# A planned two-block kernel: idle matmuls moved, a planned length shortened, the planner's leads replaced

## The chip, the cores and the metric

The kernel runs on one core of a Trainium2 chip. The metric is the device time of one execution in microseconds (us). The core has five engines that run their own instruction streams and meet through semaphores: PE (matrix multiply), DVE (vector), ACT (scalar functions), POOL and SP (here only DMA issue). PE's clock has two levels, 1.2 and 2.4 GHz; the profile gives the granted clock as a share of the higher one.

## The reference

The input is 8 images of 128 channels and 16 x 16 positions (2048 tokens). Three blocks follow each other:

```python
x = x + conv1x1(attention(group_norm(x)))        # one head, 256 positions of an image, channels 128
t = to_tokens(x)
t = t + attn(layer_norm(t))                      # 8 heads of 16, over the 256 positions of an image
t = t + ffn(layer_norm(t))                       # 8 experts of 512, the best 2 of each token, gated
out = from_tokens(t)

def ffn(x):
    topv, topi = top_k(x @ Wg, 2); w = softmax(topv)
    return sum(w_e * ((silu(x @ W[e]) * (x @ V[e])) @ W2[e]) for e in the two experts of a token)
```

## The kernel before

The images are taken in four pairs (NP = 4, pairs 0 to 3). Each pair passes through lists of stages: **conv** (norm, normhi, q, k, v, S0, S1, R0, R1, T0, T1, AV, proj, then the first layer norm with mean1, var1, root1, diag1, bc1), **pre** (the projections q0 to k3 and v of the second attention), **score** (S0 to S15: the scores of a head and an image, their maximum and exponential; R: the division by the sum), **turn** (T0 to T15: the transposes of the probabilities), **mix** (AV, Wo), **post** (second layer norm, the gate, the rank of each token within its expert, the tables of slots). Two more lists hold the expert weights' splits into a high and a low half (**weights**, W0 to W4) and DVE's preparation of the second attention's weights (**prepare**, Z0 to Z4). Products are made in three matmuls of such halves.

No engine's order is written by hand for this part. A function plan(), run on the host when the kernel is built, holds for each stage and engine a length in us (SCORE, TURN and their like, from line 30) and what it waits for. It then places one stage after another: among the stages that are ready it takes the one with the smallest begin minus LEADS[list][pair]. The order so found is each engine's instruction order; the lengths have no other effect. KEEP_UP (line 111) gives, by pair and stage name, a number of idle matmuls (a constant times itself, 128 x 512 in bf16, into the stage's own bank, overwritten at once) that PE runs ahead of that stage and ahead of its wait; plan() counts 0.226 us for each. The key is the pair and the name alone, so the convolution's T0 and the attention's T0 of a pair read one entry, and an entry of the last lines replaces an earlier one of the same key.

Behind the planned part PE waits for rows_ready (line 1433: DVE has laid out which tile of 128 rows belongs to which expert), runs 2 idle matmuls, waits for the last slot table, and turns the slots of the tiles with one matmul (line 1436). DVE makes out_row and in_row of it (L1198, L1199), then splits the weights of the last three experts (L1159, L1162), then takes the low half of the first tile (L1206). POOL gathers the tiles' tokens by in_row. PE runs 14 and 2 idle matmuls and the first transpose, and then the loop over 39 tiles (L1259 to L1261 gate and linear products, L1478 transposes, L1487 and L1489 down products). At the end the tokens' two rows are added and stored.

Lines of the prediction's steps: L944 to L965 are prepare (L950 and L953 the first half of a weight, L957 the second, L960 to L965 Z4), L985 the low half of the convolution's q and k, L1266 the idle matmuls, L1384 a score pair on PE (four matmuls), L1347 a T stage on PE, L802 its copy on ACT, L1353 the mean, L1319 the convolution's T stages, L1426 the eight matmuls of a slot table, L1436 the slot matmul.

Of the kernel before, what the change touches and what calls it, by code (L numbers as in the profile page):

```python
# [12 lines left out]
NP = BATCH // PAIR  # L13
# [11 lines left out]
UNITS = PAIR * HEADS  # L25
# [32 lines left out]
for _u in range(UNITS):  # L58


    SCORE[f"S{_u}"] = ((dict(dve=0.59, act=0.9), [(f"S{_u - 1}", "pe")]) if _u % 2 else
                       (dict(pe=0.55, dve=0.59, act=0.9), []))
    SCORE[f"R{_u}"] = (dict(dve=0.09, pool=1), [(f"S{_u}", "act")])
    TURN[f"T{_u}"] = (dict(pe=0.7, act=0.48), [(f"R{_u}", "pool")])
for _k in range(GROUPS):
# [9 lines left out]
for _k in range(2):  # L75
# [37 lines left out]
           (0, "q1"): 4, (1, "var1"): 2,  # L113
           (NP - 2, "table"): 9, (NP - 1, "mean2"): 9, (NP - 1, "var2"): 4, (NP - 1, "gate"): 2,
           (NP - 1, "rank"): 14, (NP - 1, "table"): 22,
           **{(_p, f"T{_u}"): 2 if _p == NP - 1 else 1 for _p in range(NP) for _u in range(UNITS)},
           **{(NP - 1, f"S{_u}"): 1 for _u in range(UNITS)}}

LEADS = dict(post=(0.585, 0.084, 0.11, 0.808), weights=(0.0, 0.0, 0.0, -0.885), prepare=(-1.659, 0.0, 0.0, 0.0), mix=(3.105, 0.68, 0.234, 0.2),
             turn=(2.88, 0.769, 0.286, 0.362), score=(3.033, 0.689, 0.461, 0.355), pre=(3.191, 0.796, 0.68, 0.177), conv=(-0.39, 2.89, 3.123, 0.522))

# [36 lines left out]
def plan():  # L162
# [72 lines left out]
    while any(queues.values()):  # L235
        best = None
        for (engine, name), queue in queues.items():
            if queue and all(x in done for x in queue[0][2]):
# [5 lines left out]
                if engine == "pe":  # L244
# [5 lines left out]
                    begin = max(begin, taken[-1][0])  # L250
                rank = (begin - LEADS[name][key[1]], key[1])
                if best is None or rank < best[0]:
# [16 lines left out]
def build(nc, x, gn_w, gn_b, wq0, bq0, wk0, bk0, wv0, bv0, wp0, bp0,  # L269
# [4 lines left out]
    with ctx:  # L274
# [193 lines left out]
        slots_bank = next(b for n, b in enumerate(bank) if n not in (BANKS["post", NP - 1, "table"], BANKS["post", NP - 1, "xrows"]))  # L468
# [48 lines left out]
        def stages(engine, l0, l1):  # L517

            for _, who, name, p, s in PLAN:
                if who == engine:  # L520
                    (l0 if name in ("weights", "prepare") or (name == "conv" and s in CONV) else l1)(p, s)
# [732 lines left out]
        def _(pe):  # L1254
# [8 lines left out]
            def keep_up(o, count):  # L1263

                for _ in range(count):
                    m.matmul(o[:], idle_x[:, 0:128], idle_x[:], start=True, stop=True)  # L1266
# [163 lines left out]
            stages("pe", l0, l1)  # L1430


            pe.wait_ge(rows_ready, 1)
            keep_up(slots_bank, 2)
            pe.wait_ge(l1_table, NP)
# [11 lines left out]
            weights = {}  # L1447
# [85 lines left out]
```

## Time and profile before

| | |
|---|---|
| runs | 407.57, 409.33, 410.17 us; median 409.33 |
| profiled execution | 407.12 us, span 405.4 us from first to last instruction |
| busy, share of the span | PE 85%, DVE 77%, ACT 59%, POOL 52% |
| granted PE clock, mean | 0.950 |
| idle matmuls (L1266) | 72.0 us busy on PE |

"PEld" is PE's weight load, which runs beside the matmuls. A chain is followed back from the last instruction to what released each step; "issue" is time in which nothing the profile shows was waited for. Times in the rows count from the start of the span. A matmul's shown length contains its passage through the pipeline, so the starts of matmuls in a row are closer than their lengths.

### The profile page before, as it was taken

To read this page: it belongs to the slowest core of one execution; us is meant where nothing else is said; L and a number is where in the kernel's file an instruction comes from. 1 tells how busy PE (TensorE), PEld (TensorE's weight loads), DVE (VectorE), ACT (ScalarE), POOL (GpSimd) and SP (SyncE) were. 2 spreads that over 40 slices of the span, in tenths; PEclk is the share of its full clock that TensorE was granted. 3 is DMA by queue.
4 is the path that set the end of the run, shared out by engine and by line. 5 is a ranking of instruction groups with operands and counts; after the bars stand their busy time and mean duration, and the time that the engine had idled before them with its cause. 6 is when DMAs were issued, how large, how long until landed. Compare 5 with 4: busy or idle time off the path is not lost.

```text
span 405.4 us, 7423 instructions
## 1 busy us (share of the span) xinstructions
PE 344.4 (85%) x2246; PEld 255.8 (63%) x2269; DVE 310.4 (77%) x848; ACT 238.9 (59%) x631; POOL 212.1 (52%) x233
## 2 busy tenths in 40 slices
PE   6668798978898899988999779489999999999914
PEld 2244566756576676665666545248888888888712
DVE  3685577876699996687978886977888888888716
ACT  1143268889677889968888744415454545454413
POOL 6041333586235666745674560663777777776320
PEclk9698989999999999999999999779999999999965
DMA  4100000000000000006000339000111111110035
GB/s 137 29 5 2 0 2 1 2 1 0 2 0 27 2 1 2 2 0 182 2 2 1 105 92 321 4 26 25 45 47 45 43 44 40 43 34 28 13 120 193
DMA packets 19447, 16.90 MB, mean 42 GB/s; under 512 B 4778, under 2 KB 16306, under 8 KB 19408
## 3 DMA queue, kind: packets, MB, share of 16 engines
q1 hardware_dynamic: 16912, 12.21, 10.0%
q0 software_dynamic: 2496, 4.21, 3.7%
q8 instruction: 20, 0.33, 0.3%
q14 instruction: 19, 0.16, 0.1%
HBM read 12.66 MB, written 4.65 MB: 43 GB/s over the span
## 4 chain that ended last, share of the span: by engine, by line
PE 41%; DVE 30%; ACT 12%; issue 5%; POOL 5%; SPq 4%; DMA 2%; ACTq 0%; POOLq 0%; DVEq 0%
PE bank L1259 7%; PE bank L1487 6%; PE bank L1261 6%; PE bank L1260 6%; ACT p L792 5%; DVE nmax L1074 4%; PE bank L1478 4%; PE bank L1266 3%; DVE wf L1063 3%; PE bank L1489 2%; DVE wf L1159 2%; POOL p L684 2%; SPq L551 2%; ACT pt L802 1%; DVE rs L892 1%
## 5 line engine op out<-in xcount | busy, mean ns | idle before, releaser
L684 POOL TENSOR_TENSOR p<-p,rinv 128x512 f32<-128x512 f32 x64 | 66.6, 1041 | 67.0 <-DVE rinv L1080 66.9
L1266 PE MATMUL bank<-idle_x 128*128 128x512 bf16 x223 | 72.0, 426 | 4.1 <-POOL idle_x L604 1.4
L792 ACT ACTIVATE p<-bank,nmax 128x256 f32<-128x256 f32 x128 | 60.5, 487 | 14.1 <-DVE nmax L1074 13.6
L701 POOL DMA_INDIRECT ys_dram<-diag,out_row x39 | 39.4, 1011 | 30.1 <-PE bank L1444 19.6
L694 POOL DMA_INDIRECT ln<-xs_dram,in_row x39 | 40.9, 1049 | 18.8 <-issue 11.3
L853 ACT ACTIVATE p<-bank 128x512 f32<-128x512 f32 x39 | 23.3, 598 | 41.5 <-PE bank L1261 41.5
L1266 PEld LDWEIGHTS bank<-idle_x 128*128 128x128 bf16 x246 | 24.8, 109 | 30.9 <-issue 15.0
L1074 DVE TENSOR_REDUCE nmax<-bank 128x2 f32<-128x512 f32 x64 | 43.0, 671 | 0.0
L1347 PE MATMUL bank<-ident,p 128*128 128x128 f32 x256 | 39.0, 275 | 4.1 <-POOL p L684 2.8
L1213 DVE SCALAR_TENSOR_TENSOR p<-p,bank 128x512 f32<-128x512 f32 x39 | 26.8, 687 | 20.3 <-ACT p L853 20.3
L802 ACT COPY pt<-bank 128x512 f32<-128x512 f32 x64 | 37.2, 603 | 3.8 <-PE bank L1347 3.6
L1347 PEld LDWEIGHTS bank<-ident,p 128*128 128x128 f32 x256 | 31.1, 141 | 12.3 <-POOL p L684 6.4
L1259 PE MATMUL bank<-wf,neg_hi 128*128 x78 | 32.9, 422 | 1.9 <-DVE neg_hi L1206 1.8
L1260 PE MATMUL bank<-wf,neg_hi 128*128 x78 | 30.9, 396 | 0.0
L1261 PE MATMUL bank<-wf,neg_hi 128*128 x78 | 30.8, 395 | 0.0
L792 ACT ACTIVATION_READ_ACCUMULATOR p<-bank,nmax 128x1 f32 x128 | 27.5, 215 | 0.0
L1063 DVE SCALAR_TENSOR_TENSOR wf<-bank,bqk,neg_hi 128x512 fp32r<-128x512 f32 x32 | 23.2, 744 | 2.0 <-ACT neg_hi L782 1.7
L1080 DVE RECIPROCAL rinv<-sum 128x2 f32<-128x2 f32 x64 | 10.3, 161 | 18.3 <-ACT p L792 17.9
L1487 PE MATMUL bank<-wf,t_hi 128*128 x80 | 21.1, 340 | 0.7 <-DVE diag L1235 0.7
L846 ACT CAST neg_hi<-bank 128x128 fp32r<-128x128 f32 x39 | 10.4, 266 | 19.0 <-PE bank L1444 19.0
L1487 PE MATMUL bank<-wf,o_hi 128*128 x76 | 20.2, 342 | 0.5 <-DVE diag L1235 0.5
L1397 PE MATMUL bank<-pt,v_pad 128*32 128x256 f32 x256 | 17.1, 384 | 2.8 <-ACT pt L802 1.7
(270 smaller groups left out, 943.1 us busy)
## 6 DMA issues: line engine op xcount, KB each, us to landing
pt<-ys_dram SPq DMA_DIRECT2D x4, 512.0 KB, 5.4
stream<-in_x SPq DMA_DIRECT2D x4, 256.0 KB, 3.3
xs_dram<-w_raw SPq DMA_DIRECT2D x4, 256.0 KB, 3.2
p<-in_L_ffn_W SPq DMA_DIRECT2D x4, 256.0 KB, 5.4
pt<-in_L_ffn_W SPq DMA_DIRECT2D x4, 256.0 KB, 5.0
out<-stream SPq DMA_DIRECT2D x4, 256.0 KB, 2.2
xc<-in_L_ffn_W SPq DMA_DIRECT2D x3, 256.0 KB, 3.0
sq<-in_L_ffn_V SPq DMA_DIRECT2D x3, 256.0 KB, 3.3
```

The source lines that it names most:

```text
L684: g.tensor_tensor(out=p1[:, u % P_BUFS], in0=p1[:, u % P_BUFS], op=ALU.mult, in1=rinv1[:, u, :].unsqueeze(2).to_broadcast([128, KT, HW])). ...
L694: g.indirect_dma_start(x_tok[:, n % XBUFS], None, xs_dram, bass.IndirectOffsetOnAxis(ap=in_row[:, n:n + 1], axis=0), bounds_check=TOK - 1, ...
L701: g.indirect_dma_start(ys_dram, bass.IndirectOffsetOnAxis(ap=out_row[:, n:n + 1], axis=0), y_tok[:, n % XBUFS], None, bounds_check=ROWS - ...
L792: a.activation(p1[:, u % P_BUFS, q], sc[:, q], ACT.Exp, bias=nmax1[:, u, q:q + 1], accum_out=sum1[:, u, q:q + 1]).then_inc(l1_exp, 1)
L802: a.copy(pt1[:, k % 2, :, j, :], bank_of(p, s)[:].rearrange("p (k q) -> p k q", k=KT)).then_inc(l1_pt, 1)
L1074: v.tensor_reduce(nmax1[:, u], bank_of(p, s)[:].rearrange("p (q k) -> p q k", q=KT), AX.X, ALU.max, negate=True).then_inc(l1_max, 1)
L1259: m.matmul(out_, l_hi, r_hi, start=start, stop=False)
L1260: m.matmul(out_, l_hi, r_lo, start=False, stop=False)
L1261: return m.matmul(out_, l_lo, r_hi, start=False, stop=stop)
L1266: m.matmul(o[:], idle_x[:, 0:128], idle_x[:], start=True, stop=True)
L1347: i = m.transpose(o[:, at:at + 128], p1[:, u % P_BUFS, q, k * 128:(k + 1) * 128], ident[:])
L1487: m.matmul(y_bank[:, 0:2 * C], f_hi[n % 2][:, at], w[:, c].rearrange("p w d -> p (w d)"), start=c == 0, stop=False)
```

## The change

A score pair is planned with 0.3 us on PE instead of 0.55. The dict of idle matmuls has entries for the T stages of pair 3 alone (2 each, as before); those of pairs 0 to 2 are left out. All numbers of LEADS are others. Behind the planned part, ahead of the wait for rows_ready, PE runs 18 idle matmuls.

```diff
     SCORE[f"S{_u}"] = ((dict(dve=0.59, act=0.9), [(f"S{_u - 1}", "pe")]) if _u % 2 else
-                       (dict(pe=0.55, dve=0.59, act=0.9), []))
+                       (dict(pe=0.3, dve=0.59, act=0.9), []))
...
            (NP - 1, "rank"): 14, (NP - 1, "table"): 22,
-           **{(_p, f"T{_u}"): 2 if _p == NP - 1 else 1 for _p in range(NP) for _u in range(UNITS)},
+           **{(NP - 1, f"T{_u}"): 2 for _u in range(UNITS)},
            **{(NP - 1, f"S{_u}"): 1 for _u in range(UNITS)}}
...
-LEADS = dict(post=(0.585, 0.084, 0.11, 0.808), weights=(0.0, 0.0, 0.0, -0.885), prepare=(-1.659, 0.0, 0.0, 0.0), mix=(3.105, 0.68, 0.234, 0.2),
-             turn=(2.88, 0.769, 0.286, 0.362), score=(3.033, 0.689, 0.461, 0.355), pre=(3.191, 0.796, 0.68, 0.177), conv=(-0.39, 2.89, 3.123, 0.522))
+LEADS = dict(post=(0.554, 0.187, 0.199, 1.351), weights=(0.0, 0.0, 0.0, -0.325), prepare=(54.778, 0.0, 0.0, 0.0), mix=(4.528, 0.854, 0.234, 0.33),
+             turn=(4.505, 0.689, 0.328, 0.533), score=(4.437, 0.848, 0.563, 0.562), pre=(4.794, 4.353, 0.672, 0.471), conv=(-62.487, 4.431, 4.453, 0.592))
...
             stages("pe", l0, l1)
 
 
+            keep_up(slots_bank, 18)
             pe.wait_ge(rows_ready, 1)
             keep_up(slots_bank, 2)
             pe.wait_ge(l1_table, NP)
```

The first entry of the dict of idle matmuls, which both kernels have, is `(0, "T0"): 9`.

## Rows read from the trace of the kernel before

**Rows 1.** Page, the chain that ended last, shares by engine.
```profile
PE 41%; DVE 30%; ACT 12%; issue 5%; POOL 5%; SPq 4%; DMA 2%; ACTq 0%; POOLq 0%; DVEq 0%
```
**Rows 2.** Windows: stretch, length, busy PE, PEld, DVE, ACT, POOL; clock, DMA share, GB/s.
```profile
60.00:240.00 180.00, 157.95 (x1187) 114.08 (x1205) 147.69 (x431) 148.55 (x436) 104.79 (x109) 1.00 0.07 20
```
**Rows 3.** Timeline of DVE: start, us, line, operation, out<-in, [idle before].
```profile
21.46 0.23 DVE L950 TENSOR_SCALAR bqk_masked<-bqk,mask_q 128x4 f32<-128x4 f32 x1
...
22.25 0.90 DVE L957 TENSOR_TENSOR wqk_lo<-w_raw,wqk_hi 128x128 fp32r<-128x128 f32 x4
23.07 1.40 DVE L985 SCALAR_TENSOR_TENSOR wf<-bank,cols,wf 128x512 fp32r<-128x512 f32 x2
...
38.07 0.22 DVE L960 CAST wv_hi<-w_raw 128x128 fp32r<-128x128 f32 x1
...
38.73 0.42 DVE L965 TENSOR_TENSOR wo_lo<-wo_pad,wo_hi 128x256 fp32r<-128x256 f32 x1
```
**Rows 4.** Chain of the first 70 us: start, us on the chain, what.
```profile
23.15 1.33 DVE wf L985 x2
```
**Rows 5.** Timeline of PE, 23 to 30 us.
```profile
23.87 0.27 PE L1261 MATMUL bank<-w0T_hi,wf 128*128 128x128 f32 x1
...
29.52 0.66 PE L1319 MATMUL bank<-ident,p 128*128 128x128 f32 x4 [3.29 <-POOL p L650]
```
**Rows 6.** Windows of 1 us, PE alone: busy time, then granted clock.
```profile
30.00:31.00 1.00, 1.00 (x5) 0.52 0.00 0
...
33.00:34.00 1.00, 1.00 (x7) 0.77 0.00 0
...
258.00:259.00 1.00, 0.00 (x0) 0.87 0.00 0
...
268.00:269.00 1.00, 0.78 (x3) 0.51 0.02 4
```
**Rows 7.** Timeline of PE, 63 to 70 us.
```profile
63.44 0.50 PE L1384 MATMUL bank<-wf 64*128 64x256 f32 x4
63.87 0.50 PE L1259 MATMUL bank<-wf,wqk_hi 128*128 128x512 f32 x1
...
67.97 0.38 PE L1266 MATMUL bank<-idle_x 128*128 128x512 bf16 x1
68.18 0.60 PE L1347 MATMUL bank<-ident,p 128*128 128x128 f32 x4
69.79 0.47 PE L1353 MATMUL bank<-t_hi,inv_c 128*128 128x512 f32 x1 [1.01 <-POOL t_lo L658]
```
**Rows 8.** Chain, 60 to 195 us: ACT's copies, then idle matmuls, first and last of four.
```profile
70.48 0.96 ACT pt L802 x2
...
148.91 0.21 PE bank L1266
...
170.60 0.32 PE bank L1266
```
**Rows 9.** Timeline of PE, 250 to 264 us.
```profile
250.41 4.92 PE L1266 MATMUL bank<-idle_x 128*128 128x512 bf16 x22
...
259.84 1.09 PE L1426 MATMUL bank<-o_hi,neg_hi 128*128 128x128 f32 x4 [4.51 <-POOL o_lo L679]
...
260.73 1.05 PE L1426 MATMUL bank<-o_lo,neg_hi 128*128 128x128 f32 x4
...
262.98 1.03 PE L1266 MATMUL bank<-idle_x 128*128 128x512 bf16 x2 [1.20 <-DVE row_of_tile L1191]
```
**Rows 10.** Chain, 264 to 271 us.
```profile
264.02 0.29 PE bank L1436 x2
...
264.33 0.21 DVE out_row L1198
...
269.56 0.60 DVE wf L1162
...
270.68 0.50 PE bank L1259
```

## The prediction

> **What bounds the kernel now.** I read four views in this order. First the chain that ended last, for the whole span: its time lies on PE, DVE and ACT in turn, no engine has half of it [rows 1]. Then the busy times of the long middle, from 60 to 240 us, in which the planned order of convolution and attention stages runs: PE 157.95 us of 180, ACT 148.55, DVE 147.69, so three engines are nearly alike, and each idles for between an eighth and a fifth of the time [rows 2]. Such a stretch is set by the order in which the engines hand work to each other. Third, the two ends of the planned part, by timeline and chain: at about 23 us DVE alone is on the chain [rows 3, 4], and from 250 to 271 us the chain goes through the last tables, the slot matmul and DVE's weight splits [rows 9, 10]. Last the granted clock, microsecond by microsecond, around the waits of PE [rows 6]. The expert loop behind 271 us is not touched by the diff: I leave its length as it is.
>
> **The change, part by part.**
>
> *The dict of idle matmuls.* Before, every T stage of pairs 0 to 2 had one idle matmul ahead of it, and that comprehension also overwrote the literal entry 9 at (0, "T0"). Both kinds of T stage, that of the convolution (T0, T1 of a pair) and that of the attention (T0 to T15), look up the same keys. So before there are 3 x (16 + 2) = 54 such matmuls; after, the 9 comes back and is emitted twice, in front of the convolution's T0 of pair 0 and in front of the attention's T0 of pair 0: 18. The "leaving out" is thus 52 matmuls gone and 16 put on.
>
> *The matmuls that go.* 49 of the 52 lie in the middle stretch (47 attention T, 2 of pair 2's convolution). In a stream at full clock one takes (4.92 - 0.38) / 21 = 0.216 us [rows 9], with 0.38 the length of a single one [rows 7]; 49 of them are 10.6 us of PE's queue. But the chain runs through idle matmuls of these pairs at four places only, 0.21 to 0.32 us each, 0.97 us together (first and last in [rows 8]). So the gain is at least 1.0 us if nothing else moves and at most 10.6 us if PE alone set the pace. I take 2.0, near the chain's own price, as ACT and DVE are hardly less busy than PE [rows 2]. By matmul busy time PE is the fullest engine here, 88% against 83% and 82%; its weight loads take 114.08 us, 63%. The Trainium skill, "Perfetto Trace Analysis", section "Identifying the Most-Contended Engine", says that matmul busy time is a poor measure for TensorE because its instructions are pipelined, and that LDWEIGHTS busy share is the better one. By the first reading the 10.6 us would come back whole and the sum below would be -3.7; by the page's, PE has the most room of the three, only the matmuls on the chain count, and the sum would be +5.9.
>
> *The 9 ahead of the convolution's T0 of pair 0.* They are issued before PE waits for the probabilities, where PE now idles 3.29 us [rows 5]. Nine at 0.216 are 1.9 us, at half clock 3.9; the wait hides them or nearly. They could save something: after this wait the clock is down from 30 to about 33.5 us [rows 6] while PE is on the path. Bounds -1.3 us (a clock kept up) and +0.6 us (nine at half clock, past the 3.29). I take 0.
>
> *The 9 ahead of the attention's T0 of pair 0*, 8 more than before, 8 x 0.216 = 1.7 us. T1 ends at 68.78 (68.18 + 0.60); behind it in PE's queue is the mean of pair 1, which waits for POOL until 69.79, so 1.0 us is hidden and 0.7 us pushes that mean [rows 7]. ACT's copies of the two T stages start at 70.48 [rows 8], late enough not to feel it. Bounds 0 and 1.7; I take +0.7.
>
> *The lead of prepare, from -1.659 to 54.778, and that of the convolution for pair 0, from -0.39 to -62.487.* The planner takes the ready stage with the smallest begin minus lead, so as soon as normhi of pair 0 has run on DVE, all five prepare steps Z0 to Z4 outrank every stage of pair 0's convolution. Today only Z0 and Z1 stand ahead of q; Z2, Z3 and Z4 fill waits of DVE further down. Z2 is Z0's masked bias and four copies again, 21.46 to 22.25, 0.79 us; Z3 is Z1 again, 22.25 to the next start at 23.07, 0.82 us; Z4 runs from 38.07 to 39.15, 1.08 us [rows 3]. Sum 2.7 us. What is queued behind on DVE is the low half of q and k, and the chain goes straight through it [rows 4]; PE has finished q, k and v by 24.1 [rows 5] and waits. Nothing hides these 2.7 us, and nothing is refunded, as the places that the three steps leave were waits. Bounds +1.5 (a part hidden behind ACT's high halves) and +4.0 (copies that meet POOL's work, and a clock that falls in the longer wait).
>
> *18 idle matmuls behind the last table, ahead of the wait for rows_ready.* Their place in PE's queue decides. The table of pair 3 starts at 259.84, after 4.5 us without a matmul, and its eight end at about 261.78 [rows 9]; the clock fell to half (1.2 GHz) at about 258.7 [rows 6]. Today PE then waits for DVE, runs two idle matmuls from 262.98 (0.43 us each) and starts the slot matmul at 264.02 [rows 9, 10]. With the change it is not free to start it: 18 + 2 matmuls stand in front. All at half clock: 261.78 + 20 x 0.43 = 270.4, 6.4 us late. All at full clock, with the table's 1.94 us halved and done at 260.8: 265.1, 1.1 us late. Between them: the clock came back 4.0 us after PE began without a break at 29.52, and 6.0 us after 262.98 [rows 5, 6, 9]. Counted from 259.84, as the 18 close the gap, that is 263.8 to 265.8, say 264.8: 7 matmuls slow, 13 fast (2.8 us), slot matmul at 267.6. That is +3.5 us. DVE waits for it (out_row, in_row), and its nine operations on the late weights and the first tile's low half are queued behind, on the chain up to the first tile at 270.68 [rows 10]. So the whole 3.5 us reach the end. The clock that the 18 bring back is worth nothing: it is up at 269 today, before the first tile [rows 6].
>
> *The planner's length for a score pair, 0.55 to 0.3, and the other leads.* PE's own length is unchanged; only the order is. Measured from start to next start a pair holds PE 0.43 us [rows 7], between the two figures. The 32 pairs are now planned 8 us shorter than before, so the new order puts PE work somewhat too tight, and on the other hand sees the real room that the 49 leave. The trace of before does not show the new order. Bounds from the stretch: a gain of at most half PE's idle time there, 11 us [rows 2]; a loss of up to 32 x 0.13 = 4 us, if each pair that comes too late for its plan stalls its followers. I take 0.
>
> *Sum:* 2.7 + 0.7 + 3.5 - 2.0 = +4.9 us. The profiled execution took 407.12 us (span 405.4 and 1.7 around it), so 412.0 on its scale. It lies 2.2 us under the median of the runs shown, 409.33, so the forecast for the median is 414.2 us, slower by 1.2%.
>
> **The rivals.** *The middle gives back the matmuls* (PE sets the pace after all): 7 to 9 us of the 10.6 instead of 2. Speaks for it PE's 88%; against it that only 1 us of them is on the chain. Net -2 to 0: about 408.5. *The new order closes gaps* (the other side): with the matmuls gone, stages of pairs 1 and 2 start earlier and PE, ACT and DVE idle less from 60 to 240. It needs more than 11 us off the middle to beat the 6.9 us of the two ends by 1%; half of PE's idle plus the keep-up time on the chain, 12 to 16 us, would give about 402. Against it: each engine would have to be over 90% busy. *The clock falls in the middle* where an idle matmul kept PE going. For it: at 30 and 258.7 it fell after waits of 3.3 and 4.5 us [rows 5, 6, 9]; against it, it stood at full for the whole middle, in which PE's waits are short. One fall at the price of the early one, about 1.7 us of PE time lost, is little; three give about 419. *The 18 cost nothing* (the table comes late enough): that would take 3.5 off, 410.7; it needs rows_ready, now 1.2 us behind the end of the last table [rows 9], to come 5 us behind it.
>
> **How the numbers follow.** Forecast 0.44 (of which 0.04 ends under 1%); clock falls in the middle 0.12; the middle gives back or the 18 are hidden 0.29; the new order closes gaps 0.15. A measurement of this kernel tells about 1%, 4 us, from no change. So slower 0.52, same 0.33, faster 0.15. The forecast alone, with each term of the two ends half-way to its bounds, spans 411.5 to 418.2. Leaving out half of each outer case, the range is 405.0 to 420.0.
>
> **What would show it.** In the profile after: DVE with Z0 to Z4 in a row and the low half of q at about 26 us instead of 23; PE idle about 3 us ahead of S0; the slot matmul 3 to 4 us behind where it now stands to the last table; the granted clock back ahead of it. The middle should be shorter by about 2 us. Wrong if the span from the first attention score to the last table shrinks by over 8 us, or if the last table starts after rows_ready.

## The result, and the profile after

The changed kernel takes 417.99 us (median of four runs) beside 408.57 us for the kernel before in the same comparison: 9.4 us slower, ratio 1.0228 with an interval of 1.0168 to 1.0288. That is inside the range of 405 to 420 and on the side forecast (414.2), but nearly twice the forecast loss of 4.9 us. The profiled execution of it is the longest of the four, 419.56 us with a span of 417.8, so 12.4 us over the span of before: that kernel's profiled execution is a short one, 407.12 us, so the differences between the two profiles come to more than the 9.4 us of the medians. Of the two kernels called "the order alone" below, one execution in five each took over 1.5% longer than the kernel's fastest; their times are medians of all five.

The page of the changed kernel: its span and the chain by engine, against [rows 1].

```profile
span 417.8 us, 7444 instructions
PE 40%; DVE 26%; ACT 14%; issue 8%; POOL 5%; SPq 4%; DMA 3%; ACTq 0%; POOLq 0%; DVEq 0%
```

The windows of the changed kernel (stretch, length, busy PE, PEld, DVE, ACT, POOL, granted clock, DMA): the long middle against [rows 2], and a stretch in it.

```profile
60.00:240.00 180.00, 156.18 (x1139) 115.85 (x1146) 143.74 (x423) 146.36 (x435) 100.66 (x103) 0.94 0.06 17
114.00:125.00 11.00, 10.49 (x46) 9.55 (x46) 6.32 (x23) 6.17 (x18) 4.27 (x5) 0.53 0.01 1
```

49 idle matmuls have gone from the middle and eight have come, and yet its 180 us are as full: the clock is no longer at full, 0.94 on the mean. From 114 to 125 us PE works at half clock, 10.5 of 11 us busy, while DVE and ACT are little more than half busy.

The timeline of DVE in the changed kernel, from Z1's second half on, against [rows 3].

```profile
22.14 0.90 DVE L957 TENSOR_TENSOR wqk_lo<-w_raw,wqk_hi 128x128 fp32r<-128x128 f32 x4
22.96 0.23 DVE L950 TENSOR_SCALAR bqk_masked<-bqk,mask_k 128x4 f32<-128x4 f32 x1
...
23.75 0.90 DVE L957 TENSOR_TENSOR wqk_lo<-w_raw,wqk_hi 128x128 fp32r<-128x128 f32 x4
...
25.23 0.42 DVE L965 TENSOR_TENSOR wo_lo<-wo_pad,wo_hi 128x256 fp32r<-128x256 f32 x1
25.57 1.40 DVE L985 SCALAR_TENSOR_TENSOR wf<-bank,cols,wf 128x512 fp32r<-128x512 f32 x2
```

Z2, Z3 and Z4 stand ahead of the low halves of q and k, which start at 25.57 instead of 23.07.

The timeline of PE in the changed kernel: the start, against [rows 5]; the second layer norm of pair 0; the tail, against [rows 9, 10].

```profile
27.02 0.39 PE L1259 MATMUL bank<-wf 128*128 128x256 f32 x1 [3.00 <-DVE wf L985]
...
28.78 1.89 PE L1266 MATMUL bank<-idle_x 128*128 128x512 bf16 x8
32.02 0.66 PE L1319 MATMUL bank<-ident,p 128*128 128x128 f32 x4 [1.35 <-POOL p L650]
...
50.68 1.16 PE L1365 MATMUL bank<-diag,ones_f 128*128 128x128 f32 x8 [1.83 <-POOL diag L664]
...
109.85 0.73 PE L1384 MATMUL bank<-wf 64*128 64x256 f32 x8
112.69 0.47 PE L1353 MATMUL bank<-wf,inv_c 128*128 128x512 f32 x1 [2.12 <-POOL wf L658]
...
114.51 1.84 PE L1359 MATMUL bank<-inv_c_col,sq 128*128 128x1 f32 x8 [1.11 <-ACT sq L768]
...
266.25 1.08 PE L1426 MATMUL bank<-o_hi,neg_hi 128*128 128x128 f32 x4 [4.53 <-POOL o_lo L679]
...
268.86 5.15 PE L1266 MATMUL bank<-idle_x 128*128 128x512 bf16 x18 [0.22 <-issue]
273.85 0.31 PE L1437 MATMUL bank<-row_of_tile,slot_table 128*128 128x39 f32 x2
...
278.47 0.33 PE L1445 MATMUL bank<-ident,ln 128*128 128x128 f32 x1 [1.29 <-DMA ln<-xs_dram,in_row]
...
280.47 0.50 PE L1259 MATMUL bank<-wf,neg_hi 128*128 x1 [1.25 <-DVE neg_hi L1206]
```

Read from one landmark to the next, the two profiled executions differ as follows (starts of the first diag matmuls, the last table, the slot matmul and the first tile's product):

| stretch | before | after | more |
|---|---|---|---|
| start to the diag matmuls of pair 0 | 49.03 | 50.68 | 1.65 |
| to the last table | 210.81 | 215.57 | 4.76 |
| to the slot matmul | 3.97 | 7.60 | 3.63 |
| to the first tile's product | 6.87 | 6.62 | -0.25 |
| to the end | 134.72 | 137.33 | 2.61 |

So the loss sits at four places. The last is new against the forecast: at the head of the tile loop PE now stands still twice, 1.29 and 1.25 us (the last two rows), and the clock falls there. The windows of the changed kernel, PE alone, then granted clock:

```profile
281.00:288.00 7.00, 6.23 (x18) 0.52 0.13 37
```

### The profile page after: what moved, and what is told of

It reads as the page before. It is cut to its first block, busy times and chain, and to the rows that moved or that the text cites. A ratio compares the mean times of both kernels' runs of the same rounds, so it can differ in the third digit from the quotient of the medians.

```text
span 417.8 us, 7444 instructions
## 1 busy us (share of the span) xinstructions
PE 351.6 (84%) x2236; PEld 262.6 (63%) x2251; DVE 310.2 (74%) x848; ACT 237.8 (57%) x631; POOL 213.6 (51%) x233
## 4 chain that ended last, share of the span: by engine, by line
PE 40%; DVE 26%; ACT 14%; issue 8%; POOL 5%; SPq 4%; DMA 3%; ACTq 0%; POOLq 0%; DVEq 0%
PE bank L1259 7%; PE bank L1488 6%; PE bank L1261 6%; PE bank L1260 6%; ACT p L792 6%; PE bank L1479 4%; DVE nmax L1074 4%; PE bank L1490 2%; DVE wf L1159 2%; DVE wf L1141 2%; ACT pt L802 2%; DVE wf L1063 2%; PE bank L1347 2%; PE bank L1266 2%; SPq L551 2%
## 5 line engine op out<-in xcount | busy, mean ns | idle before, releaser
L1266 PE MATMUL bank<-idle_x 128*128 128x512 bf16 x213 | 61.4, 421 | 2.8 <-POOL idle_x L604 1.4
L1347 PE MATMUL bank<-ident,p 128*128 128x128 f32 x256 | 41.6, 291 | 6.0 <-POOL p L684 5.6
L1266 PEld LDWEIGHTS bank<-idle_x 128*128 128x128 bf16 x228 | 22.6, 109 | 27.3 <-issue 11.9
L1259 PE MATMUL bank<-wf,neg_hi 128*128 x78 | 33.9, 434 | 2.1 <-DVE neg_hi L1206 2.0
L1260 PE MATMUL bank<-wf,neg_hi 128*128 x78 | 31.6, 405 | 0.0
L1261 PE MATMUL bank<-wf,neg_hi 128*128 x78 | 31.5, 404 | 0.0
L792 ACT ACTIVATION_READ_ACCUMULATOR p<-bank,nmax 128x1 f32 x128 | 28.5, 223 | 0.0
L1397 PE MATMUL bank<-pt,v_pad 128*32 128x256 f32 x256 | 18.0, 399 | 2.0 <-issue 1.7
```

Source lines behind the costliest of these rows:

```text
L792: a.activation(p1[:, u % P_BUFS, q], sc[:, q], ACT.Exp, bias=nmax1[:, u, q:q + 1], accum_out=sum1[:, u, q:q + 1]).then_inc(l1_exp, 1)
L1259: m.matmul(out_, l_hi, r_hi, start=start, stop=False)
L1260: m.matmul(out_, l_hi, r_lo, start=False, stop=False)
L1261: return m.matmul(out_, l_lo, r_hi, start=False, stop=stop)
L1347: i = m.transpose(o[:, at:at + 128], p1[:, u % P_BUFS, q, k * 128:(k + 1) * 128], ident[:])
```

## The experiments

Each was timed beside the kernel before; a ratio is always to that.

**Without the 18.** The changed kernel, one line out.

```diff
-            keep_up(slots_bank, 18)
```

> The changed kernel without its 18 idle matmuls ahead of the wait for rows_ready; nothing else differs. Theory Q (they stand in front of the slot matmul in PE's queue and run at half clock after the wait of 4.5 us): from the start of the last table to the slot matmul 4.2 us, as in the kernel before, instead of 7.6; the time falls by 3.4 us against the changed kernel. Rival (the 18 bring the clock back for the loop, and without them its first tiles are slow): the slot matmul comes earlier, but the first four tiles take 2 to 4 us longer, and the time stays within 1 us.

412.34 us, 5.7 us under the changed kernel's median (ratio to the kernel before 1.0112, 1.0078 to 1.0146). Its PE timeline:

```profile
265.27 1.09 PE L1426 MATMUL bank<-o_hi,neg_hi 128*128 128x128 f32 x4 [4.51 <-POOL o_lo L679]
...
268.42 1.03 PE L1266 MATMUL bank<-idle_x 128*128 128x512 bf16 x2 [1.20 <-DVE row_of_tile L1191]
269.24 0.49 PE L1436 MATMUL bank<-row_of_tile,slot_table 128*128 128x39 f32 x2
```

From the table to the slot matmul 3.97 us again, 3.63 less. From the first tile on it takes 133.95 us instead of 137.33, so the rival, by which the 18 serve the loop, did not come. The 3.4 us there are no price of the 18 either: other kernels below with the 18 have a loop as short. By the two ratios the 18 are worth 1.2%, 4.7 us.

**Only the 18**, put into the kernel before.

```diff
+            keep_up(slots_bank, 18)
             pe.wait_ge(rows_ready, 1)
```

> The kernel before with the 18 idle matmuls ahead of the wait for rows_ready, and nothing else. Theory Q (a queue in front of the slot matmul): from the last table to the slot matmul 7.5 us instead of 4.0, and the time 3.5 us above the kernel before; the loop behind it unchanged within 0.5 us or, if the clock falls again in the wait for the first tiles, up to 3 us longer. Rival (what the 18 cost is given back by the clock): within 1 us.

412.06 us against 408.34, +3.7 (1.0079, 1.0056 to 1.0102). Table to slot matmul 8.30 us:

```profile
261.02 1.09 PE L1426 MATMUL bank<-o_hi,neg_hi 128*128 128x128 f32 x4 [4.52 <-POOL o_lo L679]
...
262.76 6.72 PE L1266 MATMUL bank<-idle_x 128*128 128x512 bf16 x19
269.32 0.31 PE L1436 MATMUL bank<-row_of_tile,slot_table 128*128 128x39 f32 x2
```

Here the clock came back at 267.3, 6.3 us behind the start of the table; in the changed kernel's execution it came back at 271.1, 4.8 us behind it. The 1.4 us more at half pace are the 0.7 us more of queue. The 18 cost what a queue of fixed count costs at the clock that is granted.

**Idle matmuls at the loop's head.** The changed kernel, 5 more in each of the two waits.

```diff
-            keep_up(y_bank, 14)
+            keep_up(y_bank, 19)
             turn(0)
-            keep_up(y_bank, 2)
+            keep_up(y_bank, 7)
```

> The changed kernel with 5 more idle matmuls in each of the two waits of PE behind the slot matmul, ahead of the first tile's transpose (1.3 us) and ahead of its first product (1.25 us); nothing else. If the fall of the clock at 281 us, in the loop's first tiles, is what the changed kernel loses behind the slot matmul, from the first tile to the end takes 134 to 135 us instead of 137.3, the clock stays at full from the slot matmul on, and the median is 1 to 2.5 us under the changed kernel's 418.0 (not every execution has the fall). Rival (the loop is bound elsewhere): the clock is up, but the time stays within 0.7 us.

415.85 us, 2.1 us under the changed kernel by medians of two comparisons (1.0168, 1.0137 to 1.0200); the interval overlaps that of the changed kernel, 1.0168 to 1.0288. Its PE timeline at the same place:

```profile
275.84 4.27 PE L1266 MATMUL bank<-idle_x 128*128 128x512 bf16 x19
280.37 0.33 PE L1445 MATMUL bank<-ident,ln 128*128 128x128 f32 x1 [0.26 <-DMA ln<-xs_dram,in_row]
280.53 1.67 PE L1266 MATMUL bank<-idle_x 128*128 128x512 bf16 x7
282.33 0.50 PE L1259 MATMUL bank<-wf,neg_hi 128*128 x1
```

The clock stays up, and from the first tile to the end it takes 134.47 us; the kernel before took 134.72. So the 2.6 us go with the fall at 281 us. That the added idle matmuls prevented it is not shown: with the same 18 but without the added ones, the profiled executions of prepare late, of new order with old idle matmuls, and of only the 18 have waits of 1.2 to 1.4 us at the same two places and no fall, and took 134.15, 133.78 and 135.25 us from there. This execution is also the longest of its five, 418.51 us.

**Prepare late.** The changed kernel with two old leads.

```diff
-prepare=(54.778, 0.0, 0.0, 0.0), conv=(-62.487, 4.431, 4.453, 0.592)
+prepare=(-1.659, 0.0, 0.0, 0.0), conv=(-0.39, 4.431, 4.453, 0.592)
```

> The changed kernel with the two old leads of prepare and of the convolution's pair 0 (-1.659 and -0.39). Only DVE's order differs: Z2, Z3 and Z4 stand at their old places; PE, ACT and POOL have the same instructions in the same order. Theory Z (the three steps delay q's low half by 2.5 us, of which the clock that the nine idle matmuls hold gives back 0.85): the first diag-by-ones matmuls of pair 0 start at about 48.2 us, 2.5 earlier than in the changed kernel and 0.8 earlier than in the kernel before, and the time falls by 2 to 2.5 us. Rival (the loss at the start is made up in the waits of the middle): the early part is 2.5 us shorter but the last table comes less than 1 us earlier.

415.35 us, 2.6 us under the changed kernel (1.0154, 1.0105 to 1.0203). DVE's timeline of it:

```profile
22.17 0.90 DVE L957 TENSOR_TENSOR wqk_lo<-w_raw,wqk_hi 128x128 fp32r<-128x128 f32 x4
23.09 1.45 DVE L985 SCALAR_TENSOR_TENSOR wf<-bank,cols,wf 128x512 fp32r<-128x512 f32 x2
```

The diag matmuls start at 48.48 us, 2.2 earlier. In the profiled execution, the longest of the four, the last table was no earlier (266.24), as the rival has it, and what it is shorter by lies in the loop. The intervals of the two kernels overlap (1.0168 to 1.0288 for the changed one), so how much of the 2.2 us reaches the end is not shown here.

**Only prepare early**, in the kernel before.

```diff
-prepare=(-1.659, 0.0, 0.0, 0.0), conv=(-0.39, 2.89, 3.123, 0.522)
+prepare=(54.778, 0.0, 0.0, 0.0), conv=(-62.487, 2.89, 3.123, 0.522)
```

> The kernel before with the two new leads of prepare and of the convolution's pair 0 (54.778 and -62.487), and nothing else: Z2, Z3 and Z4 stand ahead of q's low half on DVE, the other engines have the same instructions. Theory Z: q's low half starts 2.5 us later, the first diag matmuls of pair 0 at about 51.5 us instead of 49.0 (there are no nine idle matmuls here that hold the clock), and the time is 2.5 us above the kernel before. Rival (the middle makes it up): within 1 us of the kernel before.

Diag at 51.61 us, 2.58 later than before; the time 409.94 against 408.54, +1.4 (1.0033, 1.0014 to 1.0052). So the 2.5 us at the start are there, and by the interval 0.6 to 2.1 us of them reach the end; the rest is made up behind it (not in the profiled execution, the longest of the twelve, whose middle took 213.98 us).

**New order, old idle matmuls.** The changed kernel's plan, with one idle matmul at each T stage of pairs 0 to 2 when PE's instructions are written.

```diff
-PLAN, BANKS, USERS = plan()
+PLAN, BANKS, USERS = plan(); KEEP_UP.update({(_p, f"T{_u}"): 1 for _p in range(NP - 1) for _u in range(UNITS) if (_p, _u) != (0, 0)})
```

> The changed kernel, order of all engines unchanged, with one idle matmul again in front of each T stage of pairs 0 to 2 (the nine at T0 of pair 0 stay). Theory O (the middle lost its 4.8 us by the new order: PE waits for the second layer norm of pair 0 with nothing beside it, and the clock falls in that wait): the clock still falls at about 114 us, and from the first diag matmuls to the last table it takes 215.6 us or up to 2 us more. Theory K (it lost them since the idle matmuls are gone, and these had held the clock): the clock stays at full from 60 to 240 us, and the stretch is 4 to 5 us shorter, about 211.

418.87 us, no better than the changed kernel (1.0285, 1.0239 to 1.0331). The middle took 215.01 us, 0.56 less, and the clock fell at 114 again; two later falls, at 168 and 178 us, are gone. So the missing idle matmuls are not what the middle lost, as Theory O has it.

**Old order, new idle matmuls.** The kernel before in its order, with the T stages' idle matmuls of the changed kernel.

```diff
-PLAN, BANKS, USERS = plan()
+PLAN, BANKS, USERS = plan(); KEEP_UP.update({(_p, f"T{_u}"): 9 * (_p + _u == 0) for _p in range(NP - 1) for _u in range(UNITS)})
```

> The kernel before, order unchanged, with the idle matmuls of the T stages as the changed kernel emits them (none in pairs 0 to 2, nine at the two T0 of pair 0). Theory O: the clock stays at full through the middle, the stretch from the first diag matmuls to the last table, 210.8 us in the kernel before, is 0 to 2 us shorter, and the time is 1 to 3 us under the kernel before. Theory K: the clock falls at two to four places between 60 and 240 us, the stretch is 3 to 5 us longer, and the time is 2 to 4 us above the kernel before.

408.14 us against 408.77, ratio 0.9983 (0.9957 to 1.0009). Neither theory gets its time; the profiled execution is that of Theory K. The windows of PE in this kernel (busy, clock):

```profile
83.00:87.00 4.00, 4.00 (x29) 0.57 0.02 6
127.00:132.00 5.00, 4.71 (x30) 0.66 0.17 51
175.00:179.00 4.00, 3.62 (x26) 0.57 0.02 4
185.00:193.00 8.00, 7.97 (x41) 0.57 0.79 231
```

In this execution the clock falls four times in the middle in the old order too, and the middle is 2.85 us longer. It is the execution with the lowest granted clock of the ten, 0.933 over its whole span beside 0.944 to 0.958, so the median is not the price of these four falls. Over ten runs, leaving the idle matmuls out neither gave the 2 us nor cost any that can be measured.

**The order alone.** The changed kernel's order, prepare late, without the 18, with the old idle matmuls.

```diff
-prepare=(54.778, 0.0, 0.0, 0.0), conv=(-62.487, 4.431, 4.453, 0.592)
+prepare=(-1.659, 0.0, 0.0, 0.0), conv=(-0.39, 4.431, 4.453, 0.592)
-PLAN, BANKS, USERS = plan()
+PLAN, BANKS, USERS = plan(); KEEP_UP.update({(_p, f"T{_u}"): 1 for _p in range(NP - 1) for _u in range(UNITS)})
-            keep_up(slots_bank, 18)
```

> The order alone: the changed kernel's planned order with the old leads of prepare and of the convolution's pair 0, without the 18, and with the idle matmuls of the T stages as the kernel before emits them. What is left against the kernel before is the order from 60 us on. Theory O (the new order costs the middle): from the first diag matmuls to the last table 214 to 215 us against 210.8, the clock falls at about 114, and the time is 3 to 4 us above the kernel before. Rival (the order is as good as the old one, and the middle of the changed kernel was longer only by what came with it): within 1 us of the kernel before.

411.72 us against 408.34, +3.4 by the medians and +3.1 by the ratio (1.0077, 1.0047 to 1.0108), middle 213.91 us. The new order (planned length, leads and the planner's count of idle matmuls together) costs about 3 us by itself. Where the clock is down in it:

```profile
111.00:119.00 8.00, 6.62 (x30) 0.57 0.01 2
125.00:129.00 4.00, 3.78 (x18) 0.57 0.00 0
237.00:242.00 5.00, 4.32 (x14) 0.66 0.25 76
```

**The order alone, the gap filled.** As the last, and behind the planning:

```diff
+KEEP_UP.update({(0, "mean2"): 9, (0, "var2"): 4})
```

> As the run with the order alone, and 9 idle matmuls in PE's wait ahead of the mean of the second layer norm of pair 0, 4 ahead of its variance; both lie in waits of 2.1 and 1.1 us. If the low clock from 114 to 125 us is what the order costs, the clock stays at full there and the middle is 2 to 4 us shorter than with the order alone, close to 211 us. If the wait itself and the work behind it are the cost, the clock is up but the middle is within 1 us of the order alone.

In the profiled execution the clock is at full there and the middle takes 211.59 us, 2.3 less:

```profile
110.00:125.00 15.00, 12.39 (x85) 9.35 (x85) 12.80 (x40) 9.69 (x30) 7.80 (x8) 1.00 0.01 1
```

But the median is 413.21 us (1.0148, 1.0111 to 1.0184), above the order alone, and the profiled execution is the shortest of its kernel, 408.74 us. Its granted clock over the whole span is 0.957; the other four, 412.6 to 416.9 us, have 0.929 to 0.941. So these idle matmuls did not keep the clock up in every execution, and only one shows what the order costs with the clock held. How much of the order's 3 us is the low clock and how much the wait stays open.

**Only the planned length**, 0.3 in the kernel before.

```diff
-                       (dict(pe=0.55, dve=0.59, act=0.9), []))
+                       (dict(pe=0.3, dve=0.59, act=0.9), []))
```

> The kernel before with the planned PE length of a score pair at 0.3 instead of 0.55, and nothing else: the planner finds another order with the old leads. If a length below what a pair takes (0.43 us from start to next start) spoils the order by itself: middle 2 to 4 us longer and the time as much above the kernel before. If the order comes from the leads: within 1.5 us.

414.34 us against 408.34, +6.0 (1.0165, 1.0133 to 1.0196); the middle 217.19 us. With the old leads the shorter length alone makes an order that costs more than the changed kernel's. No run has the new leads with the old length, so the 3 us of the new order are not divided between the two. In this profile PE waits longer for what other engines deliver: POOL's diag 3.2 us (before 1.9), DVE's stacked q and k 2.6 us (before 1.1).

**Two versions from the parts that helped.** First the kernel before with nine idle matmuls ahead of the convolution's T0 of pair 0 and without the two ahead of the slot matmul.

```diff
-                keep_up(o, KEEP_UP.get((p, s), 0))
+                keep_up(o, 9 if (p, s) == (0, "T0") else KEEP_UP.get((p, s), 0))
-            keep_up(slots_bank, 2)
```

> A version made from the parts that helped: the kernel before, 9 idle matmuls instead of 1 ahead of the convolution's T0 of pair 0 (in PE's wait of 3.3 us), and without the 2 ahead of the slot matmul. By the theory of queues the first diag matmuls start 0.7 us earlier, as in the run with the old order and the new idle matmuls, and the slot matmul 3.3 us behind the last table instead of 4.0: 1.0 to 1.4 us under the kernel before. Rival (the clock falls elsewhere as the stages move against it): within 0.5 us.

407.41 us against 408.54, ratio 0.9984 (0.9964 to 1.0004). Diag 0.41 us earlier, slot matmul 0.55 us nearer to the table; but the 14 idle matmuls behind it run at half clock and hold the first transpose, so that the first tile comes 0.75 us later behind the slot matmul:

```profile
262.95 0.62 PE L1435 MATMUL bank<-row_of_tile,slot_table 128*128 128x39 f32 x2 [1.48 <-DVE slot_table L1151]
263.82 5.77 PE L1266 MATMUL bank<-idle_x 128*128 128x512 bf16 x13 [0.24 <-issue]
269.42 0.27 PE L1443 MATMUL bank<-ident,ln 128*128 128x128 f32 x1
```

The second leaves out the idle matmuls of the T stages of pairs 0 to 2 as well.

```diff
-PLAN, BANKS, USERS = plan()
+PLAN, BANKS, USERS = plan(); KEEP_UP.update({(_p, f"T{_u}"): 0 for _p in range(NP - 1) for _u in range(UNITS)})
```

> The version with nine early and without the two, and with no idle matmul ahead of the T stages of pairs 0 to 2 either. If these idle matmuls cost PE time that the middle feels, it is 1 us or more under that version; if they earn their time by the clock that they hold, 1 to 2 us above it; by the run with the old order and the new idle matmuls, within 0.7 us of it.

408.77 us (1.0006, 0.9976 to 1.0037), 1.4 us over the first, with the clock at 0.94 in the middle instead of 1.00; the intervals of the two overlap. Its twelve executions fall into two groups: five with a granted clock of 0.924 to 0.933 over the span took 409.5 to 411.8 us, seven with 0.944 to 0.958 took 405.8 to 409.0. The first is perhaps a little better than the kernel before; its interval does not rule out the same time.

## Why the prediction was right or wrong

**The sign and the range held; the size did not, and the step that failed is the order.** "I take 0" for the planner's length and the other leads: the order alone costs about 3 us (1.9 to 4.4 by the interval), near the 4 us that stood as the bound of loss. The ground given for zero, that the trace of before does not show the new order, was no ground for the middle of the bounds: a planned length below the measured 0.43 us [rows 7] speaks for one side, and that length alone in the old leads costs 6.0 us. That the range held is in part luck: the forecast's own span, up to 418.2, came from the terms of the two ends, and these did not bring the time there.

**The 49 matmuls that go**: forecast -2.0, measured -0.6 with an interval across zero (the nine at the convolution's T0 are in it), and in the new order nothing clear of the noise. The chain's own price, 1.0 us, was the better guide, and matmul busy time the worse one by far: of 10.6 us of PE's queue about 0.6 came back, and the two last versions, which differ in these matmuls alone, are 1.4 us apart the other way. The Trainium skill, "Perfetto Trace Analysis", section "Identifying the Most-Contended Engine", calls matmul busy time a poor measure for TensorE, and these runs agree as far as they go (10.6 us of it removed, about 0.6 us gained, with a lower clock in some of the executions). The clock that falls in the middle, the rival given 0.12, came in the profile of the changed kernel, and its 419 is nearer to the 418.0 than the forecast. But its ground, that the missing idle matmuls let the clock fall, holds for a part only: the fall at 114 us stays when they are put back, and one between 111 and 125 us is in all six profiled executions of the new order in which the waits there were not filled. Its price, 5 us for three falls, was too high for the old order: four falls go with 2.9 and 4.2 us more in the middle. The other rivals, a middle that gives the matmuls back, an order that closes gaps, and 18 that cost nothing, did not come.

**The 18**: forecast +3.5, table to slot matmul measured +3.63 in the changed kernel and +4.33 alone in the kernel before; by time +3.7 alone. Place, mechanism and size held. What failed beside it is the sentence that the clock they bring back is worth nothing to the loop: with the 14 behind them at full clock they are done early, PE stands still ahead of the first tile, and the clock can fall again, 2.6 us in one of the four profiled executions with these waits unfilled.

**Prepare**: forecast +2.7 at the low half of q, measured 25.57 - 23.07 = 2.50. "Nothing is refunded" failed: by time it is 1.4 us in the kernel before. The fall of the clock in the longer wait, named for the upper bound, came in three of the four profiled executions with the new order and early prepare, at 25 or 28 us; the one shown as the profile after is the one without it. A window of the changed kernel without the 18, PE alone, then granted clock, where the changed kernel's own is at full:

```profile
29.00:30.00 1.00, 1.00 (x4) 0.50 0.00 0
```

**The nine at the convolution's T0**: taken as 0. With the old place of prepare the diag matmuls start at 48.32 to 48.62 us in the four profiled executions that have them and at 49.03 to 49.90 in the five that have one instead; between 25 and 50 us the clock is full in those four and falls in each of the five. So they hold the clock through that wait and give back 0.4 us or more. With early prepare they did not always hold it, as said above.

**The nine at the attention's T0**: forecast +0.7; the mean of pair 1 starts 71.64 - 69.79 = 1.85 us late, of which 1.65 come from ahead, so 0.2.

The parts alone add up to 3.7 + 1.4 + 3.4 - 0.6 = 7.9 of the 9.4 us by the medians. The rest, 1.5 us, is less than the width of the intervals, so whether anything is left over is not shown. The fall at the head of the loop would be a candidate.

## What to carry to other kernels

Leads and planned lengths belong together: one length changed under unchanged leads, from 0.55 to 0.3 us, cost 6.0 us here. Whether the reason is that 0.3 lies below the measured 0.43 us, or only that it is another number than the leads were set with, no run tells; 0.43 was not tried. An idle matmul is free only where the engine would wait anyway, so count what is queued behind it: nine in a wait of 3.3 us cost nothing that shows, 18 behind a wait of 4.5 us and ahead of the slot matmul cost 3.7 us. In a stretch where three engines share the pace, the chain's price of some work was nearer to what its removal gave than its length.

## What was not expected

With the same instructions in the middle the granted clock fell in one execution and not in another: never between 60 and 240 us in the kernel before, once, from 106.8 to 110.3 us, with only the 18 put in behind. Nor did the old idle matmuls always hold it: with only prepare early, which keeps them, it fell three times, at 130, 178 and 188 us, in the one execution profiled, the longest of twelve.

Within the old order the time of the middle follows the clock by and large. One profiled execution each, from the first diag matmuls to the last table, and the granted clock from 60 to 240 us:

| kernel | clock | middle, us |
|---|---|---|
| before | 1.00 | 210.81 |
| nine early, without the two | 1.00 | 210.91 |
| only the 18 | 0.99 | 211.12 |
| only prepare early | 0.96 | 213.98 |
| old order, new idle matmuls | 0.95 | 213.66 |
| the second version (nine early, none at the other T stages of pairs 0 to 2, without the two) | 0.94 | 215.06 |

The windows behind the rows of only prepare early and of the second version, PE alone, then granted clock:

```profile
60.00:240.00 180.00, 161.73 (x1169) 0.96 0.06 19
60.00:240.00 180.00, 154.09 (x1117) 0.94 0.06 19
```

At 0.94 the clock lacks 6% of 180 us, some 10 us, and the middle is 4.2 us longer. If the falls are the cause, under half of what the clock lacks arrives, and the rest is taken up by waits. In the loop behind 271 us, where PE is busy nearly throughout, a fall that lacked 3.4 us of clock went with 2.6 us. These rows do not tell whether the falls lengthen the middle or its longer waits bring the falls; the second version's two groups of executions point the same way in time, not in cause.

With the new order the middle took 211.59 us at 0.99, with the waits filled, and 213.91 to 217.76 us at 0.94 to 0.97, there not in the clock's order.
